# Graph attention: one-hots for eight steps at a time, destination rows loaded ahead of the sums' tables

### Which function is being tuned?

```python
for l in range(2):
    xj = x[src]
    xi = x[dst]
    attn_in = concatenate([xj, rf, xi], axis=-1)          # rf = rel_emb[edge_type]
    h = leaky_relu(attn_in @ A1_w[l] + A1_b[l], 0.2)
    e = h @ A2_w[l] + A2_b[l]
    alpha = segment_softmax(e, dst, n)
    gate = sigmoid(edge_conf * G_w[l] + G_b[l])
    base_msg = (xj @ Wv_w[l] + Wv_b[l]) * rf
    agg = segment_sum((alpha * gate)[:, None] * base_msg, dst, n)
    x = relu(agg + x @ W0_w[l] + W0_b[l])
```

### Which lines change?

row_sb and hot hold eight steps in each of their two buffers in place of four. A one-hot instruction makes one pack for eight steps (128x1024 in place of 128x512), so there are eight of them a batch in place of sixteen, issued after every other sum. The rows of keys come in two loads of a batch in place of four, both ahead of the sums' tables in SyncE's queue. The counts of the semaphores follow.

```diff
--- before.py
+++ after.py
@@ -42,6 +42,7 @@
 BATCH = 16
 GROUP = 4
 GPB = BATCH // GROUP
+HALF = BATCH // 2
 SPLITS = 3
 HIGH = RELS - P
 MID0 = P - HIGH
@@ -809,9 +810,9 @@
         mask = K.sb("mask", [BATCH, 2, 3, P])
         carry_tab = K.sb("carry_tab", [1, 2, 2, BATCH])
         dstc = K.sb("dstc", [P, 2, BATCH])
-        row_sb = K.sb("row_sb", [P, 2, GROUP, 2, P], BF16)
+        row_sb = K.sb("row_sb", [P, 2, HALF, 2, P], BF16)
         got = K.sb("got", [P, GPB, GROUP, 2, D])
-        hot = K.sb("hot", [P, 2, 4, GROUP, P], BF16)
+        hot = K.sb("hot", [P, 2, 4, HALF, P], BF16)
         bent = K.sb("bent", [P, GROUP, D])
         unread = K.sb("unread", [P, 2, GROUP, D], BF16)
         straight_sum = K.sb("straight_sum", [P, 2, BATCH])
@@ -894,19 +895,19 @@
                                  C.carry_tab[bass.ds(k - 1, 1), :, :].rearrange("b f j -> b (f j)")
                                  ).then_inc(norm_in[q], 16)
                 if logits:
-                    for g in range(GPB):
-                        waits(sp, hot_ready, k * GPB + (g - 1))
-                        sp.dma_start(row_sb[:, g % 2, :, :, :].rearrange("p s f e -> p (s f e)"),
-                                     over_partitions(C.row_tab[bass.ds(k * BATCH + g * GROUP, GROUP), :]
+                    for h in range(2):
+                        waits(sp, hot_ready, k * 2 + (h - 1))
+                        sp.dma_start(row_sb[:, h, :, :, :].rearrange("p s f e -> p (s f e)"),
+                                     over_partitions(C.row_tab[bass.ds(k * BATCH + h * HALF, HALF), :]
                                                      .rearrange("(a s) w -> a (s w)", a=1))
-                                     ).then_inc(rows_in[g % 2], 16)
-                        if norm and g == 1:
-                            sums_tables(k, 1 - par)
+                                     ).then_inc(rows_in[h], 16)
+                    if norm:
+                        sums_tables(k, 1 - par)
                 elif par == 0:
 
-                    sp.wait_ge(hot_ready, NBATCH * GPB - 1)
+                    sp.wait_ge(hot_ready, NBATCH * 2 - 1)
                     sp.dma_start(row_sb[:, 0, :, :, :].rearrange("p s f e -> p (s f e)"),
-                                 over_partitions(C.row_tab[0:GROUP, :].rearrange("(a s) w -> a (s w)", a=1))
+                                 over_partitions(C.row_tab[0:HALF, :].rearrange("(a s) w -> a (s w)", a=1))
                                  ).then_inc(rows_in[0], 16)
                     sums_tables(k, 1 - par)
             run_batches(sp, emit)
@@ -956,16 +957,17 @@
 
 
                         place = fetch_places(pe, blk_q[:, par, :], g * GROUP, BLOCKS * 3 * D)
-                        pe.wait_ge(hot_ready, grp + 1)
+                        if g % 2 == 0:
+                            pe.wait_ge(hot_ready, k * 2 + (g // 2 + 1))
                         waits(pe, msg_ready, grp - 1)
                         for j in range(GROUP):
 
                             for n, pack in enumerate(RELP):
-                                pe.matmul(z_ps[g % 2][:, j, :], hot[:, g % 2, pack, j, :],
+                                pe.matmul(z_ps[g % 2][:, j, :], hot[:, g // 2, pack, g % 2 * GROUP + j, :],
                                           C.rel_tabs[:, n, :, :].rearrange("p f d -> p (f d)"),
                                           start=(n == 0 and j % 2 == 0), stop=False, skip_group_check=True)
                             for s in range(3):
-                                pe.matmul(z_ps[g % 2][:, j, 0:D], hot[:, g % 2, 3, j, :],
+                                pe.matmul(z_ps[g % 2][:, j, 0:D], hot[:, g // 2, 3, g % 2 * GROUP + j, :],
                                           node_q[:, bass.ds(place[j] + s * D, D)],
                                           start=False, stop=False, skip_group_check=True)
                         for j in range(GROUP):
@@ -983,7 +985,7 @@
                                   ).then_inc(logit_ready, 1)
                     if norm and g == 1:
 
-                        wait_alone(pe, norm_step, k * NS + (4 - NS), passed)
+                        wait_alone(pe, norm_step, k * NS + (2 - NS), passed)
                         pe.matmul(small_ps[0:1, 0, :], before[:, P - 1:P], C.ident[0:BATCH, 0:BATCH],
                                   start=True, stop=True).then_inc(norm_turned, 1)
                     if norm and g == 2:
@@ -1058,15 +1060,13 @@
             dve.memset(C.acc[:, :, :], 0.0).then_inc(cleared, 1)
             dve.wait_ge(cleared, 2)
 
-            def one_hots(k0, par, g, pack):
-
+            def one_hots(k, h, pack):
 
                 if pack == 0:
-                    dve.wait_ge(rows_in[g % 2], k0 * (16 * GPB // 2) + (par * GPB // 2 + g // 2 + 1) * 16)
-                    waits(dve, z_ready, (k0 + par) * GPB + (g - 1))
-                keys = row_sb[:, g % 2, :, pack // 3, :]
-                hots = dve.tensor_scalar(hot[:, g % 2, pack, :, :], keys, C.iota_part[:, pack % 3:pack % 3 + 1],
-                                         None, ALU.is_equal)
+                    dve.wait_ge(rows_in[h], k * 16 + 16)
+                    waits(dve, z_ready, k * GPB + (2 * h - 2))
+                hots = dve.tensor_scalar(hot[:, h, pack, :, :], row_sb[:, h, :, pack // 3, :],
+                                         C.iota_part[:, pack % 3:pack % 3 + 1], None, ALU.is_equal)
                 if pack == 3:
                     hots.then_inc(hot_ready, 1)
 
@@ -1082,7 +1082,7 @@
                                   ALU.is_equal).then_inc(sel_ready, 1)
 
             for pack in range(4):
-                one_hots(0, 0, 0, pack)
+                one_hots(0, 0, pack)
 
             def emit(k0, par, logits, norm, sums):
                 k = k0 + par
@@ -1131,8 +1131,8 @@
                     if sums and j == 0:
                         dve.wait_ge(norm_turned, k * 3 - 3)
                         dve.tensor_copy(wgt[:, par, 1, :], small_ps[:, 2, :]).then_inc(norm_step, 1)
-                    if logits:
-                        one_hots(k0, par, 1, j)
+                    if logits and j % 2 == 0:
+                        one_hots(k, 1, j // 2)
                     if sums and j == 0:
                         done(12, 2)
                         dve.tensor_tensor(wgt[:, par, 0, :], wgt[:, par, 1, :], gate[:, par, 0, :], ALU.mult
@@ -1167,8 +1167,8 @@
                     for j in range(GROUP):
                         if sums:
                             add_step(k, par, g - 1, j, place)
-                        if logits:
-                            one_hots(k0, par, g + 1, j)
+                        if logits and j % 2 == 0:
+                            one_hots(k + g // 2, 1 - g // 2, (g % 2) * 2 + j // 2)
                         if norm and g == 1 and j == 0:
                             done(3)
                             dve.tensor_tensor(top[:, :], before[:, :], after[:, :], ALU.max
```

### What did one profiled run look like?

The page is one execution under the profiler, slowest core; times in us unless marked ns, Lnnn a source line. Parts: engine busy times, 40 slices in busy tenths (PEclk is TensorE's granted clock), DMA queues, the critical chain, the costliest instruction groups (busy, mean ns, idle before and its releaser), DMA issues. The chain is left out here.

```text
span 7758.8 us, 194351 instructions
## 1 busy us (share of the span) xinstructions
PE 5989.5 (77%) x46725; PEld 4980.0 (64%) x46725; DVE 5288.3 (68%) x15840; ACT 3704.1 (48%) x19399; POOL 5249.4 (68%) x5032
## 2 busy tenths in 40 slices
PE   1589999999999958999999999994255555555554
PEld 0278888888888836888888888883233333333332
DVE  3878888888888878888888888886533333333334
ACT  0367777777777735777777777773000000000002
POOL 0077777777777705777777777772477777777771
PEclk9999999999999979999999999996555555555556
DMA  5344444444454434444445445443311111111113
GB/s 125 102 140 143 142 144 144 142 144 143 140 145 142 142 109 146 143 142 144 143 143 144 142 141 143 143 141 112 98 53 53 53 53 53 53 53 53 53 53 108
DMA packets 709910, 894.58 MB, mean 115 GB/s; under 512 B 326063, under 2 KB 454999, under 8 KB 709847
## 3 DMA queue, kind: packets, MB, share of 16 engines
q0 software_dynamic: 214032, 548.99, 24.4%
q1 hardware_dynamic: 495815, 344.88, 16.0%
HBM read 824.24 MB, written 68.91 MB: 115 GB/s over the span
## 5 line engine op out<-in xcount | busy, mean ns | idle before, releaser
L927 POOL DMA_INDIRECT a_got<-source_tab,a_index x3328 | 3653.3, 1098 | 1021.5 <-issue 896.9
L964 PE MATMUL a_z_ps<-rel_tabs,a_hot 128*128 128x256 bf16 x16640 | 2370.5, 273 | 59.7 <-DVE a_hot L1068 40.0
L1330 PE MATMUL s_sum_ps<-s_got,s_sel 128*128 128x129 f32 x3328 | 1149.2, 478 | 1116.0 <-DVE s_sel L1346 910.2
L1312 POOL DMA_INDIRECT s_got<-h_tab,s_index x1664 | 1577.7, 948 | 509.4 <-issue 497.6
L1330 PEld LDWEIGHTS s_sum_ps<-s_got,s_sel 128*128 128x128 f32 x3328 | 800.3, 317 | 1464.8 <-DVE acc L1356 706.1
L964 PEld LDWEIGHTS a_z_ps<-rel_tabs,a_hot 128*128 128x128 bf16 x16640 | 1458.6, 98 | 252.0 <-issue 69.0
L1356 DVE TENSOR_TENSOR acc<-acc,s_sum_ps 128x129 f32 x1664 | 482.4, 290 | 1324.5 <-PE s_sum_ps L1330 1174.1
L1068 DVE TENSOR_SCALAR a_hot<-a_row_sb,iota_part 128x512 bf16<-128x512 bf16 x3336 | 1171.5, 352 | 118.6 <-DMA a_row_sb<-row_tab 118.0
L973 PE MATMUL a_z_ps<-a_got,ident 128*128 128x128 f32 x6656 | 1054.0, 291 | 133.5 <-DMA a_got<-source_tab,a_index 124.7
L1014 ACT ACTIVATE a_msg<-a_msg,a_wgt 128x128 f32<-128x128 f32 x3328 | 1064.8, 403 | 155.3 <-DVE a_wgt L1138 155.3
L1100 DVE SCALAR_TENSOR_TENSOR acc<-acc,a_shrink,a_sum_ps 128x129 f32 x3328 | 1109.5, 333 | 9.1 <-DVE acc L1100 2.9
(11 more groups left out here) (194 smaller groups left out, 5215.2 us busy)
## 6 DMA issues: line engine op xcount, KB each, us to landing
a_row_sb<-row_tab SPq DMA_DIRECT2D x834, 256.0 KB
a_got<-source_tab,a_index POOLq DMA_INDIRECT x3328
s_got<-h_tab,s_index POOLq DMA_INDIRECT x1664, 2.5
source_tab<-n_out SPq DMA_DIRECT2D x196, 128.0 KB, 1.7
own_tab<-n_out SPq DMA_DIRECT2D x196, 64.0 KB, 1.5
m_own<-own_tab SPq DMA_DIRECT2D x28, 448.0 KB, 3.7
a_gate<-gate_tab SPq DMA_DIRECT2D x416, 8.0 KB
skip_tab<-l_other SPq DMA_DIRECT2D x1, 6272.0 KB, 23.6
```

What stands on the lines that cost most here:

```text
L927: pool.indirect_dma_start(got[:, g, j, :, :].rearrange("p f d -> p (f d)"), None, C.source_tab, bass.IndirectOffsetOnAxis(ap=index[:, par, ...
L964: pe.matmul(z_ps[g % 2][:, j, :], hot[:, g % 2, pack, j, :], C.rel_tabs[:, n, :, :].rearrange("p f d -> p (f d)"), start=(n == 0 and j % 2 ...
L1312: pool.indirect_dma_start(got[:, g, j, 0:D], None, C.h_tab, bass.IndirectOffsetOnAxis(ap=index[:, par, n:n + 1], axis=0)).then_inc(got_in[ ...
L1330: mm = pe.matmul(sum_ps[j // 2][:, j % 2, 0:AW], sel[:, g % 2, j, :], got[:, g, j, :], start=True, stop=True)
```

### How long did it take before?

| | before |
|---|---|
| time of the profiled execution | 7760.55 us |
| its span | 7758.8 us |
| PE busy | 5989.5 us (77%) |
| VectorE busy | 5288.3 us (68%) |
| GpSimd busy | 5249.4 us (68%) |
| ScalarE busy | 3704.1 us (48%) |

### Did it help?

Change in run time: +1.8%.

The kernel after takes 7897.91 us (four runs, 7893.77 to 7904.0) against 7758.59 us for the kernel before, run beside it: a ratio of 1.018 with a 95% interval of 1.0162 to 1.0198, 139 us slower. TensorE's mean granted clock was 0.84 in both.

What follows compares the result with a forecast made beforehand. The prediction took GpSimd's gathers to bound attention (3653.3 + 1021.5 = 4675 us), counted none of VectorE's 475 us saved, and allowed 25 us from shorter gathers; it forecast 7735 us, range 7640 to 7790.

Steps and rivals of the forecast that it cites:

- GpSimd's gathers set the time of the attention stage: Attention stage: 3328 gathers with the idle time after them make 4675 us, practically the whole attention time of both layers.
- VectorE's saved work does not lie on the path to the end: VectorE in attention: 475 us of shorter one-hots and removed waits for destination rows bring nothing to the end.
- The size of a one-hot: VectorE: a 1024-column one-hot estimated at 490 ns, so 1664 of them take 815 instead of 1171 us.
- The step that failed: GpSimd's gathers: one-hots or row loads, issued half as often, cause 500 us of extra length; a twentieth going away gains 25 us.
- GpSimd never waits for VectorE: Attention: GpSimd runs barely a group ahead although buffers allow four, so VectorE's 475 us lie off the path.
- The strongest way to the other side: GpSimd's gathers: longer one-hots hold each up 20 ns more, 67 us over 3328 gathers, giving 7827 us.

### Why was the prediction wrong?

**Where it was right.** It said that GpSimd's gathers set the time of the attention stage and that VectorE's saved work does not lie on the path to the end. Both held: one-hots fell from 1171.5 to 803.4 us, the waits for rows of keys from 118.6 to 1.1 us, and the kernel took 139 us more, of which 137 are the longer gathers (3653.3 to 3790.2 us).

**The size of a one-hot.** It put a one-hot of 1024 columns at 490 ns; it takes 481.

**The step that failed.** The prediction forecast what the change does to the length of a gather, and put it at a gain of 25 us: a twentieth of the 500 us that gathers in attention take beyond those of the neighbour sums, supposed to come from the one-hots or the row loads, both of which the change issues half as often. It was a loss of 137 us, and neither was the cause. In the kernel before, gathers lost 508 us beyond 945 ns each: 410 to the selectors (the comparisons with the destinations, with the scans just ahead of some of them), 70 to the multiplication by the sign (VectorE's, of ScalarE's absolute values of a group) and 23 to one-hots. Row loads cost little if anything: with the changed kernel's loads and one-hots kept and the multiplication alone replaced, the mean gather fell from 1139 to 979 ns. Selectors and multiplication are VectorE operations with two SBUF inputs, the change doesn't touch them, and what they cost depends on when they run; a term for that is missing from the prediction. It compared two groups by their means and did not look at the long gathers one by one, though the timeline of the kernel before already showed one of 1.54 us around a selector:

```profile
2006.00 1.54 POOL L927 DMA_INDIRECT a_got<-source_tab,a_index  x1 [0.30 <-issue]
2006.06 0.66 DVE L1080 TENSOR_TENSOR a_sel<-iota_free,a_dstc 128x512 f32<-128x512 f32 x1
```

**"GpSimd never waits for VectorE".** Nearly true for semaphores: between 2000 and 2700 us of the kernel before, 11.3 us of GpSimd's idle time ended with VectorE, never more than 0.3 us at a time, as long as an issue takes. It is false inside the instruction: a gather that meets such an operation near its start ends about 0.82 us after that operation does. No wait shows in the profile, only a longer gather.

**The main cause of the loss.** With less to do, VectorE reaches the multiplication early and starts it as soon as ScalarE is done, and in the loop's new rhythm that is 118 to 160 ns ahead of a gather in the second group of a batch (10th to 90th percentile), where such a start holds the gather up. The time that gathers lost to it went from 70 to 181 us, 111 of the 137. With the multiplication replaced by an operation of equal length and one SBUF input, the changed kernel took 7646.0 us and the unchanged 7717.1: the same change is then 71 us faster, in kernels whose gathers no longer set the time. With the multiplication kept and only released later by ScalarE, the changed kernel took 0.984 of the time before in place of 1.018.

**The strongest way to the other side**, longer one-hots holding GpSimd up for 20 ns more on each gather and 7827 us, had the route, a longer gather, and the wrong holder: gathers lost 11 us to the wide one-hots where they had lost 23 to the narrow. The gather grew by 41 ns.

**The two parts of the change.** The rows of keys ahead of the tables, alone and with the old one-hots, cost 1.02% (80 us), and again it was the multiplication (70 to 177 us lost to it). With all of the change but one-hots of 512 in pairs, the kernel was 0.35% slower, with short gathers and another limit. The parts don't add; each moves the operations against the gathers.

**What stays open.** Why the loop settles where it does was read from the traces and not worked out; a forecast of the sign would have needed it. What limits the kernel with paired narrow one-hots, and the others whose gathers left the path, was not followed. With a memset put right ahead of the multiplication the loss stayed (1.0179 of before) and gathers were held up by multiplications that started after them; why is open.

### What carries over to other kernels?

Where GpSimd's gathers set the time, look at the spread of their durations and at what VectorE does in the first tenths of a microsecond of the long ones, before counting VectorE's busy time. A change that only takes work off VectorE still moves its operations with two SBUF inputs against the gathers, and may cost or give per cents; moving the release of such an operation to a moment when VectorE is idle and the gather is under way (here 7649.6 us in place of 7897.9), or giving it one SBUF input, is worth trying first. If a gain should show and doesn't, compare the same two kernels again with the suspected collision taken out of both.

### What did the runs show of the hardware?

- A VectorE operation with two SBUF inputs can hold up the instruction of an indirect DMA on GpSimd, which then ends about 0.82 us after the operation: gathers of 0.95 us took 1.39 us around a multiplication and 2.08 us where two scans and a selector followed each other. Two operations of the same length with a single SBUF input did not: a TENSOR_REDUCE of 685 ns added 1 ns, a multiplication of 683 ns with its other input in PSUM 2 ns at the median.
- It counts which starts first, but not by the profile's starts alone. Released by a semaphore out of idleness, a multiplication held a gather that started 0.05 us or more after it (615 of 624), and none that started between 0.5 us before it and 0.025 us after it (0 of 1671). Queued behind a memset it held up 389 gathers that had started 0.20 to 0.25 us ahead of it, 0.71 us each on the mean; a selector right behind a scan held up a gather that had started 0.05 us ahead of it (1.53 us in place of 0.95); queued behind an update of the sums the multiplication held up none of 196 that had started 0.2 to 0.3 us ahead.
- One-hots of bf16 columns, with one SBUF input, hold gathers up in the same way, if rarely: 43 gathers at one-hots of 1024 columns (481 ns), 254 ns each. The Trainium skill, "SBUF — State Buffer", section "Who interferes with whom", says of VectorE's 2-port modes, which a tensor_scalar can enter, that they contend with GpSimd. The trace agrees as far as these 43 go.
